# Graph kernel: first norm's sums merged by TensorE; second norm dealt over the last 52 steps of the second pass

## The chip, the core and the metric

The kernel runs on one core of a Trainium2 chip. The metric is device microseconds of one launch, the median of the runs made. PE is TensorE, DVE is VectorE, ACT is ScalarE, POOL is GpSimd, SP is SyncE.

## The reference

Two graph layers over 6250 nodes of 128 features and 206,250 edges sorted by their target, each followed by a residual sum and a layer norm:

```python
x = layernorm(x + gat(x, w1, w2, a, src, dst))       # attention, softmax over each target's edges, 8 heads
x = layernorm(x + mix(x, edge_weight, (src, dst)))   # weighted mean of the sources, mixed in at 0.3

def mix(x, weight, edges):
    enhanced = segment_sum(x[src] * weight[:, None], tgt)
    counts = maximum(segment_sum(weight, tgt), 1e-8)
    mask = (counts > 1e-8)[:, None]
    return x * (1 - 0.3 * mask) + enhanced / counts[:, None] * (0.3 * mask)
```

## The kernel before

Edges are cut into 1612 tiles of 128, nodes into NT = 49 tiles. A step handles one pair of edge tile and node tile; from one step to the next one of the two goes on by one, and 1664 steps (104 groups G of K = 16, each of J = 4 batches of B = 4) cover all pairs. Because an edge tile or the node tile advances at each step, node tile t has had its last step by step 1611 + t, whatever the edges are. The node tile of a step is read from a table into registers.

**First pass** (`weave`, called for all groups): rows of the table are gathered by POOL, logits and the softmax are made, and `sums` on PE (L710) and `add` on DVE (L1225) sum them into `acc`, which has two halves, for even and odd steps.

**First norm** (`final0` on POOL and DVE, 7 chunks of CT = 7 node tiles): POOL's `merge` (L503) adds the halves of `acc` of a chunk. DVE's `scales0` makes the reciprocals of the softmax's denominators (L1309, L1311, L1313), `scale_sums0` (L1338) scales the merged sums into `work`; the sum with x is made by DVE for even chunks (`add_x0`, L1346) and by POOL for odd ones (L515). Then `statistics` (L1370, and L1376 for the mean and variance), ACT's root (L976), DVE's `factors` (L1383, L1385), and ACT's seven normalizations (L981) and a rounded copy of the chunk (L985, the high half of `x1_parts`; DVE's `low`, L1433, makes the low half). The memory of `x1_parts` is that of `acc`. SP writes each normalized chunk to the table in memory. `x1_parts` and the later `picks` take the places of `acc` and of the first 28 tiles (4 chunks) of `x_sb`.

**Second pass** (`weave1` on DVE, `sums1` on PE, `gather` on POOL): POOL issues one indirect DMA for each edge tile (L539) into a ring of 64 places, 1412 in all; the last batch of every second group up to group 100 (50 batches) is not gathered but made by PE from `x1_parts` and one-hot `picks` (`share`, L803), which DVE (L1442) and ACT (L948, L951) make. For each step PE multiplies (L784) with a matrix `S`, DVE adds the sum into `acc1` (`add1`, L1470) and makes S for the same step of the next group (`flag1`, L1449). SP counts the batches that have landed (L448), and PE waits for the edge tiles of its batch by that count. POOL waits before each batch for the sums of the batch that lies 3 behind it (L536). Nothing of the last norm starts before the last sum.

**Second norm** (`final1`): after its last gather POOL adds the halves of `x1_parts` into `x_sb` for all chunks (L551), since `picks` has overwritten part of it, and multiplies chunks 1 to 6 of the sums by their share (L557). DVE makes the shares (`scales1`, L1320 to L1327) and the first chunk's product (L1329), then for each chunk mixes (`mix_x1`, L1357), takes the statistics and the factors. ACT takes roots and normalizes, and SP writes each chunk out (L461), the last 106 rows by a DMA of their own (L462).

Each engine runs its instructions in the order in which they are written.

Of the kernel before, what the change touches and what calls it, by code (L numbers as in the profile page):

```python
# [30 lines left out]
def graph_kernel(nc, x, src, dst, edge_weight, w1, w2, a, out):  # L31
# [42 lines left out]
    LEAD = NT // B + 1  # L74
    assert FULL_LAPS % 2 == 0
# [4 lines left out]
    ALIGN = 32  # L80
    assert NT % OHS == 0 and BEHIND == 3 and J == 4 and max(b - a for a, b in zip(CUTS, CUTS[1:])) <= OHS
# [13 lines left out]
    with ctx:  # L95
# [9 lines left out]
        def sems(names):  # L105
# [91 lines left out]
        fin = rows[:, :, :].rearrange("p k w -> p (k w)")[:, 2 * CT * C:2 * CT * C + 6 * NT].rearrange("p (i t) -> p i t", i=6)  # L197
# [11 lines left out]
        turn_banks = quarters[0:3] + [xT_bank]  # L209

# [27 lines left out]
        raw_zero, raw_in, raw_turn, turned_ps, src_turned, place_made, fin_even = sems(  # L238
            "raw_zero raw_in raw_turn turned_ps src_turned place_made fin_even")
# [10 lines left out]
        x1_out, out_done, ones_set, acc1_zero = sems("x1_out out_done ones_set acc1_zero")  # L250
# [98 lines left out]
        def _(sp):  # L349
# [100 lines left out]
            for rnd, (table, done) in enumerate(((x1_rows, x1_out), (out, out_done))):  # L450
# [5 lines left out]
                for c in range(CHUNKS):  # L456
                    sp.wait_ge(fin_done[rnd], (c + 1) * CT)
# [9 lines left out]
        def _(pool):  # L467
# [33 lines left out]
            def merge(c):  # L501

                pool.tensor_tensor(acc[:, chunk(c), 0, 0:C], acc[:, chunk(c), 0, 0:C], acc[:, chunk(c), 1, 0:C], ALU.add) \  # L503
                    .then_inc(fin_merged[0], 1)

            def final0():

                merge(0)
                merge(1)
                for c in range(CHUNKS):  # L510
                    if c + 2 < CHUNKS:
                        merge(c + 2)
                    if c % 2 == 1:
                        pool.wait_ge(fin_w[0], c + 1)
                        pool.tensor_tensor(x_sb[:, chunk(c), :], x_sb[:, chunk(c), :], work[:, 1], ALU.add).then_inc(fin_x[0], 1)  # L515
# [33 lines left out]
            pool.wait_ge(pick_used, SHARED * NT)  # L549
            for c in range(CHUNKS):  # L550
                pool.tensor_tensor(x_sb[:, chunk(c), :], x1_parts[:, chunk(c), 0, :], x1_parts[:, chunk(c), 1, :], ALU.add) \  # L551
                    .then_inc(fin_merged[1], 1)
            pool.wait_ge(fin_small[1], 5)
            for c in range(1, CHUNKS):
                if c >= 2:
                    pool.wait_ge(fin_x[1], c - 1)
                pool.tensor_tensor(work[:, c % 2], acc1[:, chunk(c), 0:C],  # L557
                                   fin[:, 5, chunk(c)].rearrange("p (t o) -> p t o", o=1).to_broadcast([P, CT, C]),
                                   ALU.mult).then_inc(fin_w[1], 1)
# [3 lines left out]
        def _(pe):  # L563
# [181 lines left out]
            weave(last_group(3), spreads=False, chain=False, middle=False)  # L745


# [4 lines left out]
            tr.then_inc(turned_ps, 1)  # L752

# [17 lines left out]
            def sums1(G):  # L771
                places(G)
                rest = leads(G)
                for j in range(J):
# [12 lines left out]
                    share(G, j)  # L787

# [30 lines left out]
        def _(act):  # L819
# [143 lines left out]

            for rnd in range(2):
                if rnd == 1:
# [6 lines left out]
                    groups1(act, weave1)  # L972
                for c in range(CHUNKS + 1):
# [15 lines left out]
        def _(dve):  # L989
# [315 lines left out]
            def scales0(part, n):  # L1305

                v = fin_small[0]
                den = acc[:, part, :, C:WX]
                dve.tensor_tensor(den[:, :, 0, :], den[:, :, 0, :], den[:, :, 1, :], ALU.add).then_inc(v, 1)  # L1309
                dve.wait_ge(v, n + 1)  # L1310
                dve.tensor_scalar(den[:, :, 0, :], den[:, :, 0, :], 1e-30, None, ALU.max).then_inc(v, 1)  # L1311
                dve.wait_ge(v, n + 2)
# [223 lines left out]
```

## Time and profile before

| | |
|---|---|
| median of 3 runs | 4071.18 us (4071.1 to 4074.68) |
| the profiled execution | 4073.97 us, span 4072.2 us |
| mean granted TensorE clock | 0.957 of full |
| busy: PE, DVE, ACT, POOL | 3372.6, 3445.1, 2812.0, 3003.8 us |
| first norm, from the last sum to the first gather | 2195.8 to 2250.7 us |
| second pass, from the first gather to the last sum | 2250.7 to 4023.9 us |
| second norm and the last write | 4023.9 to 4072.2 us |

Times in the rows are microseconds from the start of the span. A group of instructions with a count has the time from the first one's start to the last one's end. The time in square brackets is how long the engine stood idle before it, and who ended that. A granted clock of 1.00 is TensorE's 2.4 GHz, 0.50 is 1.2 GHz.

### The profile page before, as it was taken

What the parts mean: (1) busy time and instruction counts of PE and PEld (TensorE: products, weight loads), DVE (VectorE), ACT (ScalarE), POOL (GpSimd) and SP (SyncE); (2) the same over time, 40 slices, a digit from 0 to 9 for tenths busy, and PEclk for the clock granted to TensorE, in tenths of its full rate; (3) what the DMA queues carried; (4) which work ended last, traced back from release to release, by engine and by line L of the source; (5) the groups of instructions that cost most, each with busy time, mean ns of one, the idle gap of its engine ahead of it and who ended that gap; (6) DMA issues with size and microseconds to landing.
All of it is one profiled execution on the core that took longest, in us unless ns stands there. A gap on an engine that the chain in (4) does not pass through costs nothing.

```text
span 4072.2 us, 115056 instructions
## 1 busy us (share of the span) xinstructions
PE 3372.6 (83%) x24310; PEld 3082.4 (76%) x24311; DVE 3445.1 (85%) x11631; ACT 2812.0 (69%) x5830; POOL 3003.8 (74%) x3131
## 2 busy tenths in 40 slices
PE   6887777777787778777874899999999999999992
PEld 5776666666676666666663799999999999999882
DVE  5787887787788878887878899999999999999986
ACT  4655555555555555555553999999999999999872
POOL 6777777777777777777774677777777777777775
PEclk8999999999999999999996999999999999999995
DMA  7322222222222222222221222222222222222222
GB/s 160 65 59 59 59 59 59 60 60 59 60 59 60 60 60 59 60 59 60 59 59 37 74 61 61 61 61 61 59 61 61 61 61 61 61 61 61 61 56 56
DMA packets 224590, 253.42 MB, mean 62 GB/s; under 512 B 100945, under 2 KB 173650, under 8 KB 224258
## 3 DMA queue, kind: packets, MB, share of 16 engines
q0 software_dynamic: 99264, 211.16, 22.3%
q1 hardware_dynamic: 124994, 39.31, 4.1%
q14 instruction: 303, 2.48, 0.2%
q8 instruction: 29, 0.48, 0.0%
HBM read 238.61 MB, written 14.02 MB: 62 GB/s over the span
## 4 chain that ended last, share of the span: by engine, by line
POOL 27%; PE 25%; issue 21%; DVE 16%; DMA 5%; DVEq 4%; ACT 1%; POOLq 0%; SPq 0%; ACTq 0%
POOL rows L539 27%; PE psU L803 11%; PE psP L784 5%; DVE hj L1470 3%; PE psP L710 3%; DMA rows<-hi_rows,idx_g 3%; PE psU L657 2%; PE psU L661 2%; DVE S L1449 2%; DVE picks L1442 2%; DVE rows L1214 2%; DVEq L1470 1%; DVE acc L1225 1%; DVE weighted L1109 1%; DVE logits L1117 1%
## 5 line engine op out<-in xcount | busy, mean ns | idle before, releaser
L539 POOL DMA_INDIRECT rows<-hi_rows,idx_g x1664 | 1587.2, 954 | 509.6 <-issue 484.5
L539 POOL DMA_INDIRECT rows<-x_rows,idx_g x1412 | 1332.9, 944 | 445.3 <-issue 412.8
L803 PE MATMUL psU<-x_parts,picks 128*128 128x256 f32 x9800 | 1256.8, 284 | 65.1 <-DVE picks L1442 57.9
L803 PEld LDWEIGHTS psU<-x_parts,picks 128*128 128x128 f32 x9800 | 1184.6, 190 | 67.3 <-issue 58.1
L951 ACT ACTIVATE picks<-picks,one_col 128x512 fp32r<-128x512 f32 x1200 | 773.9, 708 | 0.0
L657 PE MATMUL psU<-rows,ident 128*128 128x272 f32 x1664 | 494.3, 421 | 305.5 <-DMA rows<-hi_rows,idx_g 273.3
L710 PE MATMUL psP<-rows,S 128*128 128x136 f32 x3328 | 533.0, 298 | 137.8 <-DVE acc L1225 121.6
L784 PE MATMUL psP<-rows,S 128*128 x3328 | 562.7, 304 | 94.0 <-DVE hj L1470 44.7
L657 PEld LDWEIGHTS psU<-rows,ident 128*128 128x128 f32 x1664 | 292.9, 196 | 408.7 <-DMA rows<-hi_rows,idx_g 222.5
L784 PEld LDWEIGHTS psP<-rows,S 128*128 128x128 f32 x3328 | 472.8, 195 | 157.1 <-issue 138.1
L710 PEld LDWEIGHTS psP<-rows,S 128*128 128x128 f32 x3328 | 446.7, 198 | 190.3 <-DVE acc L1225 165.0
L1449 DVE SCALAR_TENSOR_TENSOR S<-psC,neg_local_g,weight_g 128x128 f32<-128x128 f32 x1680 | 576.6, 344 | 0.0
L1470 DVE TENSOR_TENSOR hj<-hj,psP 128x129 f32 x1664 | 473.8, 285 | 111.1 <-PE psP L784 55.6
L846 ACT ACTIVATE S<-neg_iota,neg_local_g 128x128 f32<-128x128 f32 x1680 | 530.2, 386 | 8.1 <-DVE small L1100 8.1
L1225 DVE TENSOR_TENSOR acc<-acc,psP 128x136 f32 x1664 | 441.9, 286 | 81.7 <-DVE acc L1225 28.6
L661 PEld LDWEIGHTS psU<-hj,ST 128*128 128x128 f32 x3328 | 455.0, 193 | 34.6 <-issue 0.5
L661 PE MATMUL psU<-hj,ST 128*128 x3328 | 459.6, 282 | 0.3 <-issue 0.3
L1109 DVE SCALAR_TENSOR_TENSOR weighted<-psU,a_relu 128x512 f32<-128x512 f32 x416 | 286.3, 688 | 203.1 <-PE psU L661 191.0
L948 ACT ACTIVATE picks<-weighted,neg_node_id 128x512 fp32r<-128x512 f32 x600 | 409.0, 716 | 69.5 <-PE psU L803 64.3
L857 ACT ACTIVATE ST<-psT 128x512 f32<-128x512 f32 x417 | 243.1, 583 | 305.3 <-PE psT L636 282.5
L948 ACT ACTIVATE picks<-logits,neg_node_id 128x512 fp32r<-128x512 f32 x600 | 410.4, 716 | 40.2 <-PE psU L803 34.9
L1442 DVE TENSOR_TENSOR picks<-weighted,psC 128x512 fp32r<-128x512 f32 x625 | 422.8, 677 | 9.9 <-PE psU L803 9.9
(176 smaller groups left out, 3483.2 us busy)
## 6 DMA issues: line engine op xcount, KB each, us to landing
rows<-hi_rows,idx_g POOLq DMA_INDIRECT x1664
rows<-x_rows,idx_g POOLq DMA_INDIRECT x1412
starts<-starts_flat SPq DMA_DIRECT2D x832, 8.0 KB
starts<-starts_flat SPq DMA_DIRECT2D x832, 0.1 KB
ST<-edge_rows SPq DMA_DIRECT2D x50, 256.0 KB
through<-through_flat SPq DMA_DIRECT2D x208, 0.5 KB
hi_rows<-rows SPq DMA_DIRECT2D x12, 272.0 KB
x_rows<-x_sb SPq DMA_DIRECT2D x7, 448.0 KB, 3.0
```

Of the source, the lines that this page charges most:

```text
L539: pool.indirect_dma_start(rows[:, slot(G) + k, 0:width], None, table, bass.IndirectOffsetOnAxis(ap=idx_g[:, slot(G) // K if rnd == 0 else ...
L657: pe.matmul(U[:, 2 * i:2 * i + 2, 0:WX], ident[:, :], rows[:, s0 + 2 * i:s0 + 2 * i + 2, :], start=True, stop=True, skip_group_check=True)
L661: mm = pe.matmul(U[:, k, 0:WX], ST[:, j % 2, k * P:k * P + P], hj[:, ds(tile_of[j * B + k], 1), :], start=False, stop=True, skip_group_che ...
L710: mm = pe.matmul(psP[i][:, e * 256:e * 256 + WX], S[:, slot(Q) + k, :], rows[:, slot(Q) + k, :], start=True, stop=True)
L784: mm = pe.matmul(psP[i][:, e * 256:e * 256 + W1], S[:, slot(G) + k, :], rows[:, ds(place_of[k], 1), 0:W1], start=True, stop=True)
L803: mm = pe.matmul(U[:, e, :], picks[:, t % OHS, e * P:e * P + P], x1_parts_r[:, t, :, :].rearrange("p h c -> p (h c)"), start=(t == 0 and e ...
L846: op = act.activation(S[:, s0 + k, :], neg_iota[:, :], ACT.Square, scale=-1.0, bias=neg_local_g[:, parity(G), j * B + k:j * B + k + 1])
L948: act.activation(picks[:, t % OHS, :], shared_id[buf % 2], ACT.Square, bias=neg_node_id[:, t:t + 1]).then_inc(odd_square, 1)
L951: act.activation(picks[:, t % OHS, :], picks[:, t % OHS, :].bitcast(fp32), ACT.Relu, scale=-1.0, bias=one_col[:, :]) \
L1442: dve.tensor_tensor(picks[:, t % OHS, :], shared_id[buf % 2], psC[:, P + t:P + t + 1].to_broadcast([P, B * P]), ALU.is_equal) \
L1449: op = dve.scalar_tensor_tensor(out=S[:, slot(G) + k, :], in0=psC[:, 0:P], scalar=neg_local_g[:, parity(G), k:k + 1], in1=weight_g[:, pari ...
L1470: dve.tensor_tensor(at, at, psP[k // 2 % 2][:, k % 2 * 256:k % 2 * 256 + W1], ALU.add).then_inc(added1, 1)
```

## The change

- **First norm.** PE merges the halves of `acc`: per chunk 14 matmuls with the identity, two for each tile, summed in PSUM (`merged`, the banks of psU). DVE's `scales0` runs once over all 49 tiles, `scale_sums0` reads PSUM. POOL's seven merges go; POOL makes the sum with x for chunks 1 to 6, DVE for chunk 0. The 13 transposes of the source indices move ahead of PE's last `weave`.
- **Second norm.** `weave1` calls `final_tile(t)` at step 1611 + t. It mixes tile t - 7, takes the statistics of the tile before that, and at the ends of chunks makes variances, shares and factors. ACT multiplies the sums by the shares tile by tile (`share_sums`) and normalizes (`normalize1`) as soon as factors are there. What is left behind the last step is the last chunk's mixing and statistics, the last factors, and its normalization, four tiles by ACT and three by DVE.
- **x for the mix.** For chunks 0 to 3 PE adds the halves of `x1_parts` into PSUM (`merge_x1`, 14 matmuls a chunk): chunks 0 and 1 behind batches 400 and 402, chunk 2 behind 407, chunk 3 behind 408. Chunks 4 to 6 are read from `x_sb`, which nothing overwrote. POOL has nothing behind its last gather.
- The last group makes no flags and no indices for a group that does not exist.

```diff
             def final0():
-                merge(0)
-                merge(1)
-                for c in range(CHUNKS):
-                    if c + 2 < CHUNKS:
-                        merge(c + 2)
-                    if c % 2 == 1:
...
+                for c in range(1, CHUNKS):
+                    pool.wait_ge(fin_w[0], c + 1)
+                    pool.tensor_tensor(x_sb[:, chunk(c), :], x_sb[:, chunk(c), :], work[:, c % 2], ALU.add).then_inc(fin_x[0], 1)
...
-            pool.wait_ge(pick_used, SHARED * NT)
-            for c in range(CHUNKS):
-                pool.tensor_tensor(x_sb[:, chunk(c), :], x1_parts[:, chunk(c), 0, :], x1_parts[:, chunk(c), 1, :], ALU.add) \
-                    .then_inc(fin_merged[1], 1)
-            pool.wait_ge(fin_small[1], 5)
-            for c in range(1, CHUNKS):
...
+            pe.wait_ge(added, NS)
+            pe.wait_ge(src_turned, len(turn_banks))
+            for c in range(CHUNKS):
+                if c >= 2:
+                    pe.wait_ge(fin_w[0], c - 1)
+                for i in range(CT):
+                    for e in range(2):
+                        mm = pe.matmul(merged[c % 2][:, i * C:i * C + C], ident[:, :], acc[:, c * CT + i, e, 0:C], start=(e == 0), stop=(e == 1))
+                mm.then_inc(fin_merged[0], 1)
...
+            def merge_x1(c):
+                if c < 2:
+                    pe.wait_ge(share_rows, SHARED)
+                else:
+                    pe.wait_ge(fin_x[1], (c - 1) * CT)
+                for i in range(CT):
+                    for h in range(2):
+                        mm = pe.matmul(merged[c % 2][:, i * C:i * C + C], ident[:, :], x1_parts[:, c * CT + i, h, :], start=(h == 0), stop=(h == 1))
+                mm.then_inc(fin_merged[1], 1)
...
+            def share_sums(c):
+                act.wait_ge(fin_small[1], 5 * (c + 1))
+                for t in range(c * CT, c * CT + CT):
+                    act.activation(acc1[:, t, 0:C], acc1[:, t, 0:C], ACT.Copy, scale=f_share[:, t:t + 1]).then_inc(fin_w[1], 1)
...
+                    for c in range(CHUNKS):
+                        if c >= 1:
+                            root1(c - 1)
+                        share_sums(c)
+                        if c >= 1:
+                            normalize1(c - 1)
+                    root1(CHUNKS - 1)
+                    normalize1(CHUNKS - 1)
...
+            def mix_x1(t):
+                c, i = t // CT, t % CT
+                if i == 0:
+                    if c < LOST:
+                        dve.wait_ge(fin_merged[1], c + 1)
+                    dve.wait_ge(fin_small[1], 5 * (c + 1))
+                dve.wait_ge(fin_w[1], t + 1)
+                xt = merged[c % 2][:, i * C:i * C + C] if c < LOST else x_sb[:, t, :]
+                dve.scalar_tensor_tensor(out=x_sb[:, t, :], in0=xt, scalar=f_keep[:, t:t + 1],
+                                         in1=acc1[:, t, 0:C], op0=ALU.mult, op1=ALU.add).then_inc(fin_x[1], 1)
...
+            def final_tile(t):
+                c, i = t // CT, t % CT
+                if c >= 1:
+                    mix_x1(t - CT)
+                    if i >= 1:
+                        statistics1(t - CT - 1)
+                if c >= 2 and i == 1:
+                    factors(1, c - 2)
+                if i == CT - 1:
+                    if c >= 1:
+                        statistics1(t - CT)
+                        variances1(c - 1)
+                    scales1(c)
...
             def final1():
-                scales1()
-                for c in range(CHUNKS):
...
+                factors(1, CHUNKS - 2)
+                for t in range(NT - CT, NT):
+                    mix_x1(t)
+                    statistics1(t)
+                variances1(CHUNKS - 1)
                 factors(1, CHUNKS - 1)
+                dve.wait_ge(fin_rs[1], CHUNKS)
+                for t in range(NT - TAIL, NT):
+                    s, i = rstd[:, (CHUNKS - 1) % 2], t % CT
+                    op = dve.tensor_scalar(x_sb[:, t, :], x_sb[:, t, :], s[:, 1, i:i + 1], s[:, 2, i:i + 1], ALU.mult, ALU.add)
+                op.then_inc(fin_tail, 1)
...
                         add1(G, j * B + i)
-                        flag1(near(G, 1), j * B + i)
+                        if not ending:
+                            flag1(near(G, 1), j * B + i)
+                        if isinstance(G[0], int) and 0 <= number(G) * K + j * B + i - LAST < NT:
+                            final_tile(number(G) * K + j * B + i - LAST)
```

`scales1(c)` is five small operations on one chunk, `factors` two; `ending` is the last group; TAIL is 3, LAST 1611 and LOST 4.

## Rows read from the trace of the kernel before

**Rows 1.** POOL's waits, 2252 to 4012 us: waiter, releaser, total, times, longest.
```profile
POOL rows L539 <- issue: 412.1, 1349, 1.4
POOL rows L539 <- PE psP L784: 17.1, 56, 0.3
```
**Rows 2.** POOL's timeline: start, duration, instructions; first and last gather, the merges.
```profile
2250.71 0.96 POOL L539 DMA_INDIRECT rows<-x_rows,idx_g  x1 [14.21 <-DMA x_rows<-x_sb]
...
4013.72 0.94 POOL L539 DMA_INDIRECT rows<-x_rows,idx_g  x1 [0.31 <-issue]
4014.68 14.40 POOL L551 TENSOR_TENSOR x_sb<-x_parts 128x896 f32<-128x896 f32 x7
```
**Rows 3.** ACT's timeline in the first norm: first and last normalizations.
```profile
2217.95 2.80 ACT L981 ACTIVATE x_sb<-x_sb,rstd 128x128 f32<-128x128 f32 x7 [2.63 <-DVE rstd L1385]
...
2244.42 2.79 ACT L981 ACTIVATE x_sb<-x_sb,rstd 128x128 f32<-128x128 f32 x7
```
**Rows 4.** DVE's timeline in the first norm.
```profile
2196.09 1.95 DVE L1311 TENSOR_SCALAR acc<-acc 128x56 f32<-128x56 f32 x1
...
2206.17 0.33 DVE L1311 TENSOR_SCALAR acc<-acc 128x336 f32<-128x336 f32 x1
2206.54 2.25 DVE L1313 RECIPROCAL acc<-acc 128x336 f32<-128x336 f32 x1
2208.83 1.09 DVE L1338 TENSOR_TENSOR rows<-acc 128x896 f32<-128x896 f32 x1
...
2216.11 1.81 DVE L1385 SCALAR_TENSOR_TENSOR rstd<-mv,rstd 128x7 f32<-128x7 f32 x1
```
**Rows 5.** POOL's timeline in the first norm.
```profile
2195.89 9.89 POOL L503 TENSOR_TENSOR acc<-acc 128x896 f32<-128x896 f32 x4 [36.59 <-DVE acc L1225]
...
2218.99 2.07 POOL L515 TENSOR_TENSOR x_sb<-x_sb,rows 128x896 f32<-128x896 f32 x1 [1.10 <-DVE rows L1338]
```
**Rows 6.** PE's timeline at the end of the first pass and after its pause.
```profile
2188.49 6.40 PE L710 MATMUL psP<-rows,S 128*128 128x136 f32 x24 [2.16 <-DVE acc L1225]
2194.73 1.58 PE L751 MATMUL psU<-ident,hj 128*128 128x128 f32 x13
...
2255.81 4.69 PE L803 MATMUL psU<-x_parts,picks 128*128 128x256 f32 x24 [0.43 <-ACT picks L951]
2260.99 3.09 PE L803 MATMUL psU<-x_parts,picks 128*128 128x256 f32 x24 [0.48 <-ACT picks L951]
```
**Rows 7.** PE's timeline late in the second pass, a batch of four steps is x8.
```profile
3942.17 1.11 PE L784 MATMUL psP<-rows,S 128*128 x8
...
3966.86 2.08 PE L784 MATMUL psP<-rows,S 128*128 x8 [2.89 <-SPq L448]
...
4017.25 2.08 PE L784 MATMUL psP<-rows,S 128*128 x8 [3.42 <-SPq L448]
```
**Rows 8.** DVE's timeline at the start of a late group of the second pass.
```profile
4008.98 0.29 DVE L1470 TENSOR_TENSOR hj<-hj,psP 128x129 f32 x1 [0.43 <-DVE weight_g L1428]
...
4009.57 0.29 DVE L1470 TENSOR_TENSOR hj<-hj,psP 128x129 f32 x1
4009.77 0.34 DVE L1449 SCALAR_TENSOR_TENSOR S<-psC,neg_local_g,weight_g 128x128 f32<-128x128 f32 x1
```
**Rows 9.** DVE's timeline in the second norm, one chunk, and ACT's last row.
```profile
4036.49 1.89 DVE L1357 SCALAR_TENSOR_TENSOR x_sb<-x_sb,rows 128x128 f32<-128x128 f32 x7
4038.41 1.45 DVE L1370 BATCH_NORM_STATS2 stats<-x_sb 128x6 f32<-128x128 f32 x7
4039.90 0.58 DVE L1376 BATCH_NORM_AGGREGATE mv<-stats 128x2 f32<-128x6 f32 x7
4040.39 0.17 DVE L1383 RECIPROCAL rstd<-rstd 128x7 f32<-128x7 f32 x1
4040.59 0.17 DVE L1385 SCALAR_TENSOR_TENSOR rstd<-mv,rstd 128x7 f32<-128x7 f32 x1
...
4061.91 5.49 ACT L981 ACTIVATE x_sb<-x_sb,rstd 128x128 f32<-128x128 f32 x14
```

More of the change, by code:

```diff
@@ L74, in graph_kernel @@
     LEAD = NT // B + 1
+    LAST = ET - 1
+    TAIL = 3
     assert FULL_LAPS % 2 == 0
@@ L209, in graph_kernel @@
         turn_banks = quarters[0:3] + [xT_bank]
+        merged = [u[:, :, :].rearrange("p k w -> p (k w)") for u in psU]
         consts, memsets, fills, fills2 = sems("consts memsets fills fills2")
@@ L1316, in scales1 @@
-            def scales1():
-                v = fin_small[1]
-                top, part, inverse, keep, share = (fin[:, i, :] for i in range(1, 6))
-                dve.tensor_scalar(top, acc1[:, 0:NT, C], EPS_COUNT, None, ALU.max).then_inc(v, 1)
-                dve.tensor_scalar(part, acc1[:, 0:NT, C], EPS_COUNT, MIX, ALU.is_gt, ALU.mult).then_inc(v, 1)
-                dve.wait_ge(v, 2)
-                dve.reciprocal(inverse, top).then_inc(v, 1)
-                dve.wait_ge(v, 3)
-                dve.tensor_tensor(share, inverse, part, ALU.mult).then_inc(v, 1)
-                dve.tensor_scalar(keep, part, -1.0, 2.0, ALU.mult, ALU.add).then_inc(v, 1)
-                dve.wait_ge(v, 5)
-                dve.tensor_tensor(work[:, 0], acc1[:, chunk(0), 0:C],
-                                  share[:, chunk(0)].rearrange("p (t o) -> p t o", o=1).to_broadcast([P, CT, C]),
-                                  ALU.mult).then_inc(v, 1)
+                dve.wait_ge(v, 2)
@@ new lines, in statistics1, with variances1 @@
+            def statistics1(t):
+                c, i = t // CT, t % CT
+                dve.wait_ge(fin_x[1], t + 1)
+                if i == 0 and c >= 1:
+                    dve.wait_ge(fin_var[1], c)
+                dve.bn_stats(stats[:, i, :], x_sb[:, t, :]).then_inc(fin_stats[1], 1)
+            def variances1(c):
+                dve.wait_ge(fin_stats[1], (c + 1) * CT)
+                if c >= 2:
+                    dve.wait_ge(fin_done[1], (c - 1) * CT)
+                for i in range(CT):
+                    op = dve.bn_aggr(mv[:, c % 2, i, :], stats[:, i, :])
+                op.then_inc(fin_var[1], 1)
@@ L1351, in mix_x1 @@
                 if c == 0:
-                    dve.wait_ge(fin_small[1], 6)
+                    dve.wait_ge(fin_first, 1)
                 else:
-                    dve.wait_ge(fin_w[1], c)
-                for i in range(CT):
-                    xt = x_sb[:, c * CT + i, :]
-                    op = dve.scalar_tensor_tensor(out=xt, in0=xt, scalar=fin[:, 4, c * CT + i:c * CT + i + 1],
-                                                  in1=work[:, c % 2, i, :], op0=ALU.mult, op1=ALU.add)
-                op.then_inc(fin_x[1], 1)
@@ L1388, in final0 @@
             def final0():
-                scales0(chunk(0), 0)
+                scales0()
                 scale_sums0(0)
-                add_x0(0)
-                scales0(slice(CT, NT), 3)
+                add_first()
                 for c in range(CHUNKS):
```

118 lines of the change are left out of this document (68 added, 50 removed).

## The prediction

> **What bounds the kernel now.** I read the chain of waits first, then each engine's own timeline in the three stretches that the change touches. Busy shares are no help: DVE's 85% is the mean of a crowded second pass and of norms where it waits.
>
> In the second pass the chain names PE, DVE and POOL in turn, so the question is which of them can't be late without the end being late. POOL's waits answer it: between its first and last gather it stood idle 412 us "for nothing that the profile shows" and 17 us behind PE's sums, and of those none was longer than 0.3 us, the idle time it has between any two gathers [rows 1]. Its first gather starts at 2250.71 and the last ends at 4014.66 [rows 2]: 1764 us for 1412 gathers, 1.25 us each. POOL's stream is never held. So what comes before the first gather moves the whole second pass one for one, and what lies behind the last gather's rows is bare.
>
> These two stretches are 55 us (the first norm, 2195.8 to 2250.7) and 50 us (PE takes the last gathered rows at 4017.25 [rows 7], the span ends at 4072.2). Everything that can be won lies there, and in between only if the dealt work disturbs the stream.
>
> **First norm, before.** DVE and POOL slow each other at its start. POOL adds four chunks from 2195.89 in 9.89 us [rows 5]; meanwhile DVE's maximum over 56 numbers takes 1.95 us, while the same over 336 takes 0.33 us later [rows 4]. The first normalization starts at 2217.95, and seven of them end at 2247.21 [rows 3]: 22.1 us until ACT starts, then 29.3 us, 4.4 us between the starts of two chunks, for 2.8 us of normalizing each.
>
> **First norm, after.** PE's matmul of a step takes 1.11 / 4 = 0.28 us at the full clock and 2.08 / 4 = 0.52 us at half [rows 7]. 14 merging matmuls of nearly the same width: 3.9 us or 7.3 us a chunk. Which clock? PE ran its last 24 records at 0.27 us each and then 13 transposes at 0.12 us each [rows 6]: the granted clock, 0.55 before 2195, was 1.00 from 2195 to 2200. Busy PE gets it back in some 5 us at the start of the shares too, where 24 records took 4.69 us and the next 24 took 3.09 us [rows 6]. I take 3.9 us, since the merging starts one microsecond behind those sums.
> - First chunk merged at 2195.9 + 3.9 = 2199.8. Beside it `scales0` over all tiles: 0.5 + 0.4 + 2.6 (the reciprocal's 2.25 us for 336, scaled to 392) = 3.5 us [rows 4], hidden to within nothing.
> - Scaling 1.09 us [rows 4] and x's sum about as much, 2202.0. Then the second chunk's scaling (merged 2203.7, done 2204.8), statistics 2.0 us [rows 9], the third's scaling (merged 2207.6, done 2208.7), the second's statistics, factors 0.4: the first normalization starts at 2211.2 instead of 2217.95. Won: 6.8 us.
> - From there a loop on ACT and DVE: normalize 2.8, variances 0.6, factors 0.4, 3.9 us a chunk with the latencies, against 4.4. PE (3.9 us) and POOL's one addition a chunk (2.07 us [rows 5]) just keep up. Six intervals: 3.4 us won.
> - The transposes moved ahead of the last sums fit the 2.16 us in which PE waited for DVE [rows 6]; without that cover they cost 1.6 us. POOL's clearing of `acc1` stays behind its last addition and ahead of the table's landing.
>
> Sum: **10.2 us**. Bounds: if PE stayed at half clock, 7.3 us a chunk would set the pace, the last chunk merged at 2195.9 + 51.1 = 2247.0, normalized about 8.5 us later, 2255.5: a loss of 8.3. If the loop ran at ACT's own 2.8 + 0.9 + 0.2 us only and all else was free, 13 us won. One row stands for a hold: the factors took 1.81 us instead of 0.17, while POOL's 2.07 us addition ran [rows 4, 5]. In the new order statistics (2.0 us) lie between the start of that addition and the factors, so I charge nothing; at worst 1.9 us each, seven times.
>
> The Trainium skill, in SBUF — State Buffer (SBUF: two separate sides), says that VectorE and GpSimd take a shared pair of ports exclusively and one of them waits until the other's instruction is over. The 1.95 us against 0.33 agrees. By it the scaling, which now has one input in PSUM, would also escape every addition of POOL's, and the sum would be the same 10.2.
>
> **Second norm, before.** Behind the last sums: shares and the wait for POOL's 14.40 us of merges [rows 2], then seven chunks of mix 1.92, statistics 1.5, variances 0.5, factors 0.3, and ACT's end at 4067.40 [rows 9], then 4.8 us of writing.
>
> **Second norm, after.** Three things can set the end: the rows of the gathers, DVE's own work, PE's merges.
>
> DVE. A step now is the addition and the flags, 0.58 to 0.65 us (starts 0.20 apart, then 0.38 or more) [rows 8]. A dealt tile adds mix 0.28, statistics 0.21 (a seventh of the rows), and a seventh of variances 0.58, of five small operations of the shares (three dependent at 0.2, two behind them at 0.08: 0.75) and of the factors 0.35: 0.24 together [rows 9]. Some 0.1 of the time between steps is hidden by it. Together **1.25 us** a step with flags, 0.95 in the last group without them. The first seven dealt steps are nearly empty, so 30 full steps (1618 to 1647) and 12 without flags (1648 to 1659).
>
> When does it start? Batch 401 (its steps end at 1607) is taken at 3966.86 as its rows land [rows 7]; step 1618 is added near 3979.5. PE's merges of chunks 0 and 1 come in front of batches 401 and 403. At half clock they are 14.6 us and delay it by 8 us; if PE is back at full clock after 5 us of work, by 2.5. I take 2.5: 3982.
> - 30 x 1.25 = 37.5, and 1 us for the registers and casts at a group's start (0.43 of it bare [rows 8]): 4020.5.
> - The merges of chunks 2 and 3 stand in PE's queue before the sums of batches 408 and 409. PE is two pairs of steps ahead at most, 5 us of DVE's work; each merge at half clock with the next pair is 8.4 us, so DVE would wait 3 to 4 us each time; at full clock nothing. Between: 4 us. 4024.5.
> - Last group: 1 + 12 x 0.95 = 12.4, and four empty steps 1.2: 4038.1. The rows alone would allow 4021, so the last 17 us are DVE's.
> - Behind it: factors 0.4, seven times mix and its statistics in turn at 0.65 (each waits for the other), 4.5; variances 0.6, root 0.4, factors 0.4, four normalizations by ACT 1.7 (three by DVE beside them): 8.0. 4046.1. Writing 4.8: 4050.9.
>
> Won: 4072.2 - 4050.9 = **21.3 us**. ACT's share (0.4 us a tile and 0.4 to normalize, 5.9 us a chunk against DVE's 8.8) is hidden; without that cover it would wait at each chunk's first mix, 0.4 us. The writes of six chunks now lie beside the gathers. The PSUM-fed mixes I take at the flags' length. Bounds: 36 us won if DVE keeps up with the rows (then the end is 4021 + 1.5 + 8 + 4.8 = 4036), 8 us if a dealt tile costs 0.25 more and PE stays at half clock.
>
> **Sum.** 10.2 + 21.3 = 31.5 us. The profiled execution took 4073.97, so 4042.5; the median is 2.8 below it, so **4040**.
>
> **Rivals.**
> - The rows keep setting the end: the dealt work fits in the idle 18 us of DVE's last 42 us and the pipe's overlap. For it: DVE was busy only 0.6 us of each step there. Against: 1.25 a step is the gathers' own pace, with no room for what is already late. 10.2 + 36 - 1: 4026.
> - One half is weak: the first norm wins nothing (POOL's additions hold the factors, 1.6 us a chunk), or a dealt tile costs 0.25 us more by its waits, 10.5 us. 4050.
> - PE stays at half clock in all merges: first norm 8.3 lost, the dealt tail 5.5 + 3 later, so 12.8 won: 4067. The Trainium skill, in TensorE: Matmul & The Clock Gate (What's actually happening), has the throttled clock as the default that only activity releases; the 0.50 that the profile grants through the last 100 us agrees.
> - It ends slower: DVE's queue. Each dealt tile puts up to three waits for ACT and PE into the queue in front of the next addition, and PE may run only a pair ahead. If a dealt tile costs 1.4 us instead of 0.73, 42 tiles eat 28 us, and above 1.5 us the total is worse than before, some 4080. Nothing in the rows comes near it; mixes and statistics ran back to back.
>
> **Chances.** The forecast 0.52, rows set the end 0.15, one half weak 0.21, PE at half clock 0.07, DVE's queue 0.05. The forecast's own range is 4032 to 4048. The range for 8 in 10 leaves out half of each end: 4024 to 4058. A measurement of this kernel tells 0.2%, 8 us, from no change: faster 0.92, within it 0.04, slower 0.04.
>
> **What would show it.** Merges of the first norm near 3.9 us a chunk, POOL's first gather near 2240.5, 1.25 us a gather and no wait over 0.3. In the last 60 us DVE above nine tenths busy with 1.2 to 1.3 us from addition to addition, PE waiting for DVE. It is wrong if DVE waits there for PE's merges or for ACT, if the clock stays at 0.50 through the first norm, or if the first gather isn't earlier.

## The result, and the profile after

The changed kernel takes 4033.69 us (median of 4 runs, 4032.82 to 4034.34) against 4071.68 us (the kernel before, now with a fourth run): 38.0 us less, a ratio of 0.9906 with a 95% interval of 0.9893 to 0.9918. The forecast was 4040, its range 4024 to 4058. The direction, the place and both mechanisms held. Two terms were priced too high: PE's merging matmul, 2.2 us too much in the first norm, and the waits for PE's merges, 3.2 us too much in the second. Smaller errors go both ways and are listed below, and 2.6 us of the difference come from an earlier end of the first pass, which the forecast did not have.

The profiled execution took 4034.18 us, its span is 4032.4. One thing has to be known before two executions are compared: the end of the first pass wanders. With one and the same first pass it lay at 2195.80 us in the kernel before and at 2191.19 in the experiment that changes the second norm alone, and between 2189.33 and 2194.26 over the changed kernel and the ten experiments that share its first pass. So I compare stretches from one mark to the next: the first pass's last addition, the first gather, the end of the last gather, the end of the span. Inside these stretches kernels with the same code repeat to 0.1 us in the norm and to some 2 us in the stream.

| stretch | before | after |
|---|---|---|
| last addition of the first pass, at | 2195.80 | 2193.23 |
| from it to the first normalization | 22.15 | 13.12 |
| first normalization to the end of the last | 29.26 | 25.82 |
| last addition to the first gather | 54.91 | 42.43 |
| the stream, first gather to the end of the last | 1763.95 | 1765.28 |
| end of the last gather to the end of the span | 57.54 | 31.46 |

12.5 us in the first norm, 26.1 in the second, 1.3 lost in the stream and 2.6 from the earlier end of the first pass make the 39.8 us between the two spans. The last two are of the size by which executions differ.

**The first norm.** PE's timeline at the seam (start, duration, instructions, idle time before them in brackets), as the second and fourth stretch of [rows 6]:

```profile
2185.30 1.58 PE L736 MATMUL psU<-ident,hj 128*128 128x128 f32 x13
2187.62 1.32 PE L698 MATMUL psP<-rows,S 128*128 128x136 f32 x8 [0.74 <-DVE acc L1269]
2189.30 1.33 PE L698 MATMUL psP<-rows,S 128*128 128x136 f32 x8 [0.36 <-DVE acc L1269]
2190.97 1.35 PE L698 MATMUL psP<-rows,S 128*128 128x136 f32 x8 [0.34 <-DVE acc L1269]
2193.28 22.15 PE L747 MATMUL psU<-acc,ident 128*128 128x128 f32 x196 [0.96 <-DVE acc L1269]
```

The transposes now lie in PE's wait for DVE, the sums behind them take 1.33 us a batch, and the merges of all seven chunks are one row: 196 records are 98 matmuls, 0.226 us each, 3.2 us a chunk. The granted clock was 1.00 from 2185 to the merges' end. DVE's side, as [rows 4]:

```profile
2193.26 0.57 DVE L1353 TENSOR_TENSOR acc<-acc 128x392 f32<-128x392 f32 x1
2193.86 0.37 DVE L1355 TENSOR_SCALAR acc<-acc 128x392 f32<-128x392 f32 x1
2194.27 2.60 DVE L1357 RECIPROCAL acc<-acc 128x392 f32<-128x392 f32 x1
2196.91 1.09 DVE L1380 TENSOR_TENSOR rows<-psU,acc 128x896 f32<-128x896 f32 x1
2198.03 1.09 DVE L1388 TENSOR_TENSOR x_sb<-x_sb,rows 128x896 f32<-128x896 f32 x1
2199.84 1.09 DVE L1380 TENSOR_TENSOR rows<-psU,acc 128x896 f32<-128x896 f32 x1 [0.72 <-PE psU L747]
...
2217.49 0.17 DVE L1456 RECIPROCAL rstd<-rstd 128x7 f32<-128x7 f32 x1
2217.69 0.17 DVE L1458 SCALAR_TENSOR_TENSOR rstd<-mv,rstd 128x7 f32<-128x7 f32 x1
```

No row of DVE is stretched any more: the maximum over 392 numbers takes 0.37 us, with POOL idle, where 56 took 1.95 beside POOL's additions [rows 4], and the last step of each chunk's factors takes 0.17. The Trainium skill, in SBUF — State Buffer (SBUF: two separate sides), describes a pair of ports that some of VectorE's instructions and those of GpSimd take exclusively, the other waiting until the instruction is over; with that these rows agree. DVE waits for PE once, 0.72 us. ACT's rows, which answer to [rows 3], start at 2206.35 and then every 3.84 us on average:

```profile
2206.35 2.80 ACT L1025 ACTIVATE x_sb<-x_sb,rstd 128x128 f32<-128x128 f32 x7
...
2229.38 2.79 ACT L1025 ACTIVATE x_sb<-x_sb,rstd 128x128 f32<-128x128 f32 x7
```

**The stream.** POOL's waits in it (waiter, releaser, us in total, times, longest). As in [rows 1] it waits for PE, and four times for DVE's indices (so it did before, a line that [rows 1] leaves out), but never longer than the 0.3 us that also lie between two gathers without a wait (the 0.8 us, once, have no releaser):

```profile
POOL rows L538 <- issue: 409.2, 1341, 0.8
POOL rows L538 <- PE psP L780: 19.5, 64, 0.3
POOL rows L538 <- DVE idx_g L1497: 1.2, 4, 0.3
```

**The second norm.** DVE's timeline in a dealt stretch, two steps and the end of a chunk; [rows 8] show the bare step, [rows 9] the norm that lay behind the last sum:

```profile
3982.01 0.27 DVE L1544 TENSOR_TENSOR hj<-hj,psP 128x129 f32 x1
3982.20 0.34 DVE L1523 SCALAR_TENSOR_TENSOR S<-psC,neg_local_g,weight_g 128x128 f32<-128x128 f32 x1
3982.46 0.34 DVE L1399 SCALAR_TENSOR_TENSOR x_sb<-psU,scan_b,hj 128x128 f32<-128x128 f32 x1
3982.72 0.28 DVE L1408 BATCH_NORM_STATS2 stats<-x_sb 128x6 f32<-128x128 f32 x1
3982.92 0.27 DVE L1544 TENSOR_TENSOR hj<-hj,psP 128x129 f32 x1
...
3984.14 0.58 DVE L1416 BATCH_NORM_AGGREGATE mv<-stats 128x2 f32<-128x6 f32 x7
...
3985.15 0.17 DVE L1371 TENSOR_TENSOR below<-scan_b,scan_a 128x7 f32<-128x7 f32 x1
3985.23 0.17 DVE L1501 CAST neg_local_g<-neg_local 128x16 f32<-128x16 bf16 x1
3985.31 0.17 DVE L1502 COPY weight_g<-weight 128x16 f32<-128x16 f32 x1
3986.31 0.29 DVE L1544 TENSOR_TENSOR hj<-hj,psP 128x129 f32 x1 [0.83 <-PE psP L780]
```

From addition to addition 0.91 us; with the chunk's own work a seven (the seven steps that finish one chunk) takes 8.3 to 8.4 us where nothing disturbs it, 1.20 us a step. In the last group, without flags, additions follow at 0.65 us and a seven takes 7.05. The last wait shown, 0.83 us, is what PE's merges of chunks 2 and 3 cost. Behind the blocks of chunks 0 and 1 DVE waited 3.41 and 2.31 us, but nothing of that is left at the end: PE took the batches at 3967.99 and 3973.04 half a microsecond after SP had counted their rows (3967.49 and 3972.50), so there the rows still set the pace. DVE sets it from about 3977 on. The four blocks in PE's timeline are 4.70, 3.29, 4.68 and 3.29 us long; here are the last two:

```profile
3980.91 4.68 PE L802 MATMUL psU<-x_parts,ident 128*128 128x128 f32 x28
3985.43 1.06 PE L780 MATMUL psP<-rows,S 128*128 x8
3986.32 3.29 PE L802 MATMUL psU<-x_parts,ident 128*128 128x128 f32 x28
```

PE had been at half clock before, at 1.2 of its two levels of 1.2 and 2.4 GHz; the granted clock was 0.68 over the first of the two and 1.00 over the second: the block brings the clock back before it is through.

The last gather ended at 4000.94. DVE's last rows:

```profile
4017.72 0.17 DVE L1371 TENSOR_TENSOR below<-scan_b,scan_a 128x7 f32<-128x7 f32 x1
4017.98 0.29 DVE L1544 TENSOR_TENSOR hj<-hj,psP 128x129 f32 x1
4018.56 0.29 DVE L1544 TENSOR_TENSOR hj<-hj,psP 128x129 f32 x1 [0.29 <-DVE hj L1544]
4019.21 0.29 DVE L1544 TENSOR_TENSOR hj<-hj,psP 128x129 f32 x1 [0.36 <-DVE hj L1544]
4019.80 0.29 DVE L1544 TENSOR_TENSOR hj<-hj,psP 128x129 f32 x1 [0.29 <-DVE hj L1544]
...
4025.89 0.86 DVE L1485 TENSOR_SCALAR x_sb<-x_sb,rstd 128x128 f32<-128x128 f32 x3
```

The last dealt tile is done 17 us behind the last gather, far later than its rows need. Then come four additions for steps that no pair of tiles reaches, 2 us, and the last chunk. With nothing between them these four still start 0.58 to 0.65 us apart. That is the program's own order: each addition waits until the one before it is finished (`added1`), and only then does DVE's sequencer compute its address, two or three small operations of 40 to 57 ns. In no kernel here do two additions of the second pass start less than 0.57 us apart.

### The profile page after: what moved, and what is told of

Read it like the earlier page. It is cut to its first block, busy times and chain, and to the rows that moved or that the text cites. A ratio compares the mean times of both kernels' runs of the same rounds, so it can differ in the third digit from the quotient of the medians.

```text
span 4032.4 us, 115708 instructions
## 1 busy us (share of the span) xinstructions
PE 3397.7 (84%) x24618; PEld 3103.7 (77%) x24619; DVE 3420.2 (85%) x11636; ACT 2828.4 (70%) x5876; POOL 2968.7 (74%) x3114
## 4 chain that ended last, share of the span: by engine, by line
PE 29%; issue 21%; DVE 19%; POOL 18%; DVEq 6%; DMA 4%; ACT 1%; SPq 0%; POOLq 0%; ACTq 0%
POOL rows L538 18%; PE psU L819 12%; PE psP L780 6%; DVE hj L1544 5%; DMA rows<-hi_rows,idx_g 3%; PE psP L698 3%; PE psU L645 3%; DVE S L1523 3%; PE psU L649 3%; DVE rows L1258 2%; DVE picks L1516 2%; DVEq L1544 2%; DVE acc L1269 2%; DVE weighted L1153 1%; DVE logits L1161 1%
## 5 line engine op out<-in xcount | busy, mean ns | idle before, releaser
L780 PEld LDWEIGHTS psP<-rows,S 128*128 128x128 f32 x3328 | 468.7, 193 | 163.4 <-issue 145.7
L698 PEld LDWEIGHTS psP<-rows,S 128*128 128x128 f32 x3328 | 441.4, 195 | 188.5 <-DVE acc L1269 167.8
```

The costliest lines, as they stand in the source:

```text
L698: mm = pe.matmul(psP[i][:, e * 256:e * 256 + WX], S[:, slot(Q) + k, :], rows[:, slot(Q) + k, :], start=True, stop=True)
L780: mm = pe.matmul(psP[i][:, e * 256:e * 256 + W1], S[:, slot(G) + k, :], rows[:, ds(place_of[k], 1), 0:W1], start=True, stop=True)
```

## The experiments

The medians come from four sessions, in which the kernel before took 4071.7, 4070.6, 4070.1 and 4071.1 us; each ratio is to the before of its own session, and medians of different sessions are compared to a microsecond at best. The first pass's wandering is taken out by the stretches of this table. "Norm" is from the first pass's last addition to the first gather, "tail" from the end of the last gather to the end of the span.

| kernel | median, us | ratio to before, interval | norm | stream | tail |
|---|---|---|---|---|---|
| before | 4071.7 | | 54.91 | 1763.95 | 57.54 |
| changed | 4033.7 | 0.9906, 0.9893 to 0.9918 | 42.43 | 1765.28 | 31.46 |
| first norm alone | 4057.1 | 0.9967, 0.9955 to 0.9980 | 42.47 | 1763.19 | 57.52 |
| second norm alone | 4044.9 | 0.9939, 0.9923 to 0.9956 | 54.90 | 1763.93 | 31.98 |
| transposes back | 4035.1 | 0.9916, 0.9900 to 0.9933 | 44.80 | 1763.51 | 32.49 |
| no empty steps | 4030.2 | 0.9905, 0.9889 to 0.9922 | 42.46 | 1762.98 | 29.36 |
| no dealt statistics | 4028.0 | 0.9895, 0.9879 to 0.9912 | 42.44 | 1763.79 | 30.84 |
| rows late | 4030.0 | 0.9901, 0.9884 to 0.9917 | 42.41 | 1772.74 | 23.50 |
| double merges | 4049.7 | 0.9947, 0.9931 to 0.9964 | 61.37 | 1764.19 | 31.29 |
| ACT's flags | 4025.7 | 0.9891, 0.9874 to 0.9907 | 42.44 | 1763.81 | 27.42 |
| tile by tile | 4028.7 | 0.9898, 0.9881 to 0.9914 | 42.46 | 1763.92 | 29.45 |
| flags, tile by tile | 4024.0 | 0.9881, 0.9865 to 0.9898 | 42.50 | 1764.30 | 23.69 |
| the same, no dealt statistics | 4020.8 | 0.9875, 0.9859 to 0.9892 | 42.45 | 1763.99 | 21.44 |
| all, staggered | 4022.1 | 0.9878, 0.9861 to 0.9894 | 42.48 | 1763.32 | 22.74 |

### Each half alone

The first norm's hunks on the kernel before, and the second norm's hunks on the kernel before:

```diff
+            for c in range(CHUNKS):
...
+                        mm = pe.matmul(merged[c % 2][:, i * C:i * C + C], ident[:, :], acc[:, c * CT + i, e, 0:C], start=(e == 0), stop=(e == 1))
```

```diff
+                        if isinstance(G[0], int) and 0 <= number(G) * K + j * B + i - LAST < NT:
+                            final_tile(number(G) * K + j * B + i - LAST)
```

> The first norm's change alone, with the transposes ahead of PE's last sums; the second norm as before. Theory (POOL's gather stream is never held, so what is won ahead of it reaches the end whole): the first gather starts near 2235.7 instead of 2250.7 and the time is 15 us below before, near 4056.5, with the last gather 1764 us behind the first. Rival (PE, DVE or ACT set the pace of the second pass in part): the first gather is as early, but gathers are held and less than 10 us arrive, 4062 or more.

> The second norm's change alone, the first norm as before. Theory: from the end of the last gather to the end of the span 31.5 us instead of 57.5, and 1 us lost in the stream, so 25 us below before, near 4047. Rival (the two parts help one another, the earlier start being worth more with the dealt norm): 20 us or less, 4052 or more.

Both theories held. The first norm alone wins 12.4 us in its stretch and nothing elsewhere, the second 25.6 us in its own; the stream takes 1763 to 1764 us in both. By the medians they are 13.5 and 25.7 us below the before of their runs, 39.2 together against 38.0 for the whole change. So the halves add up, which is what a stream that is never held must give.

### The transposes back behind the sums

```diff
+            weave(last_group(3), spreads=False, chain=False, middle=False)
             pe.wait_ge(raw_turn, 1)
...
             tr.then_inc(turned_ps, 1)
-            weave(last_group(3), spreads=False, chain=False, middle=False)
```

> The changed kernel with the 13 transposes back behind PE's last sums. Theory (moved ahead, they keep PE busy through its wait for DVE, the granted clock rises before the last sums, and these run at 0.17 us a record instead of 0.27): the last sums take 6.4 us again instead of 5.0 with their waits, the last addition comes 2.6 us later, and the merges wait 1.7 us more for the source indices to leave the banks; 3.5 to 4.5 us above the changed kernel, near 4037.5. Rival (the earlier last sum comes from elsewhere, and only the transposes' own time counts): 1.6 us, near 4035.3, and the last sums at the rate of the changed kernel. Second rival (DVE's scales hide it): no change.

The norm's stretch grows by 2.4 us. The merges start later by that much, behind the transposes and ACT's copying out of the banks that the merges need:

```profile
2185.41 5.14 PE L698 MATMUL psP<-rows,S 128*128 128x136 f32 x20 [1.22 <-DVE acc L1269]
2190.76 0.73 PE L698 MATMUL psP<-rows,S 128*128 128x136 f32 x4 [0.20 <-DVE acc L1269]
2191.32 1.58 PE L737 MATMUL psU<-ident,hj 128*128 128x128 f32 x13
2194.83 5.37 PE L747 MATMUL psU<-acc,ident 128*128 128x128 f32 x46 [1.93 <-ACT src_idx L939]
```

Five of the six half batches of sums run at a granted clock of 0.57 here, over 5 us, much as before [rows 6]. On that half of the theory the runs don't agree: from the last rescaling to the last addition it is 8.24 us before, 7.93 here, but 6.55 in the kernel with the second norm alone, which has the transposes behind the sums too; the eleven kernels with the transposes ahead all show 6.53 to 6.56. So without them the clock may or may not be up in time, with them it was in every execution. The median is 1.5 us above the changed kernel's, or 2.5 us if each is taken against the before of its own session: less than the 3.5 to 4.5 expected, and within what the first pass's end wanders. Shown are the 2.4 us of the norm alone.

### What sets the end of the second norm

Four runs ask whether it is the rows or DVE.

```diff
-                        add1(G, j * B + i)
+                        if not (ending and j * B + i >= USED):
+                            add1(G, j * B + i)
```

`USED` is 12, the first step of the last group that no pair of tiles reaches.

> The changed kernel without the four steps behind step 1659, which no pair of tiles can reach: PE makes no sums and DVE no additions for them. Theory (DVE's own queue sets the end): DVE's four additions from 4017.98 to 4020.00 go, and the end comes 2.0 us earlier, near 4031.7. Rival (the end hangs on the last rows' sums or on ACT's normalizations, beside which the additions lie): less than 0.5 us.

2.1 us off the tail, as the theory has it: work on DVE's queue, which the end waits for.

```diff
+                        if b + J >= EB:
+                            pool.wait_ge(id_made, SHARED)
+                            for i in range(8):
+                                pool.memset(ST[:, :, :], 0.0).then_inc(spare_set, 1)
+                                pool.wait_ge(spare_set, i + 1)
                         gather((0, b // J), min(J, EB - b))
```

> The changed kernel with eight chained clearings of an unused buffer by POOL ahead of its last three batches of gathers, some 8 us. Theory (DVE takes the last batches about 10 us after their rows have landed): the last gather ends 8 us later, the stretch from there to the end shrinks by as much, and the time stays at the changed kernel's within 1 us. Rival (the rows still set the end): 8 us more, near 4041.5.

POOL's clearings took 8.03 us, and the tail shrank by 8.0. Stream and tail together are 1796.2 us against 1796.7 in the changed kernel: nothing of the 8 us reaches the end, to within the 2 us by which streams differ. The last three batches of rows have that much slack: the gathers no longer set the end.

```diff
+                if t < NT - CT:
+                    dve.sem_inc(fin_stats[1], 1)
+                    return
                 dve.bn_stats(stats[:, i, :], x_sb[:, t, :]).then_inc(fin_stats[1], 1)
```

> The changed kernel without the 42 statistics (BATCH_NORM_STATS) of the tiles dealt over the steps; only the last chunk has its own, so the other chunks are normalized with stale numbers. Theory (DVE's own queue sets the end from about step 1624 on): 42 x 0.20 = 8.4 us less work on DVE's queue, of which up to the rows' arrival may come back, and from the last gather's end to the end of the span about 23.5 us instead of 31.5. Rival (the rows or ACT set the end, DVE's work lies beside them): 30 us or more.

A miss: the tail is 30.8 us, where 23.5 was expected. 8.4 us of DVE's data path are gone and 0.6 us arrived. (The edit leaves a semaphore instruction in the place of each statistic; what that costs, this run can't tell.) The steps with flags did get quicker, from 0.91 us between additions to 0.71. The trace shows where the gain went. At the first step behind chunk 2's end DVE waits for PE, longer than in the changed kernel:

```profile
3983.78 0.29 DVE L1547 TENSOR_TENSOR hj<-hj,psP 128x129 f32 x1 [1.69 <-PE psP L780]
```

And in the last group additions still come every 0.58 to 0.66 us, with nothing between a mix and the next addition, and DVE waits there three times for PE, 1.7 us in all, PE running at a granted clock of 0.50 (the changed kernel waits 0.84 us there):

```profile
4003.12 0.29 DVE L1547 TENSOR_TENSOR hj<-hj,psP 128x129 f32 x1
4003.32 0.34 DVE L1399 SCALAR_TENSOR_TENSOR x_sb<-x_sb,scan_b,hj 128x128 f32<-128x128 f32 x1
4003.70 0.29 DVE L1547 TENSOR_TENSOR hj<-hj,psP 128x129 f32 x1
```

So "DVE's queue" was too coarse. The next runs separate its parts. In the first, ACT makes the flags for groups 102 and 103 behind its last picks, and DVE makes none; this kernel and the four below it in the table leave the empty steps out too, so their tails are read against 29.36 us.

```diff
+                            op = act.activation(S[:, g % RING * K + k, :], neg_iota[:, :], ACT.Square, scale=-1.0,
+                                                bias=late_local[:, n:n + 1])
...
+                            op = act.activation(S[:, g % RING * K + k, :], S[:, g % RING * K + k, :], ACT.Relu,
+                                                scale=late_weight[:, n:n + 1], bias=weight[:, g * K + k:g * K + k + 1])
...
-                        if not ending:
+                        if not flagged:
                             flag1(near(G, 1), j * B + i)
```

> The kernel without the empty steps, and in it ACT makes the flags of the last two groups while it idles behind its last picks: 28 flags of two operations each, 0.77 us, 21.6 us of ACT's 29 idle ones; DVE makes none of them. Theory (DVE's queue sets the end, a flag is 0.26 us on it): 28 x 0.26 = 7.3 us off, from the last gather's end to the end of the span 29.4 - 7.3 = 22 us, until the rows set the end in part; near 4023.5 to 4025. Rival (ACT's flags come late for PE, or the shares behind them on ACT do): PE or DVE waits for ACT near step 1632, and 3 us or less are won.

ACT did its part, 20 us of flags done 9 us before its first share is asked for. The tail shrank by 1.9 us, not 7.3. DVE gets through chunk 2 sooner and then stands at PE's block:

```profile
3981.49 0.29 DVE L1578 TENSOR_TENSOR hj<-hj,psP 128x129 f32 x1 [2.87 <-PE psP L794]
...
3985.51 0.29 DVE L1578 TENSOR_TENSOR hj<-hj,psP 128x129 f32 x1 [0.81 <-PE psP L794]
```

```profile
3975.07 5.76 PE L816 MATMUL psU<-x_parts,ident 128*128 128x128 f32 x28
```

Counted from the end of the last gather, chunk 3's shares are made at -6.5 us in the changed kernel, at -6.9 without the empty steps, which lie behind it, and at -6.8 here, with the flags off DVE; without the dealt statistics it was -5.9. So the kernels with less work on DVE reach chunk 3 no sooner. In this one the time is PE's: DVE waited 3.7 us for it.

### The merge blocks, dealt tile by tile

```diff
+                    for t in range(2 * CT, LOST * CT):
+                        if isinstance(G[0], int) and number(G) * J + j == (LAST + t) // B:
+                            merge_tile(t)
...
-                return (LAST + (c - 1) * CT + CT + 3) // B
```

> The kernel without the empty steps, with PE's merges of chunks 2 and 3 dealt tile by tile behind the sums of the batches 403 + t / 4 instead of in two blocks of 14 matmuls behind batches 407 and 408. Theory (with DVE at full work the two blocks cost DVE only the 0.8 us wait that the trace shows): from the last gather's end to the end 29.4 - 0.8 = 28.6 us. Rival (PE's matmuls between the sums delay every pair's sums): 30 us or more.

> ACT's flags and the tile-by-tile merges together. Theory (the flags were worth 7 us of DVE's queue, but in their run DVE met PE's merge block of 5.76 us and waited 2.9 + 0.8 us for it, and for rows before; the block, not DVE, set when chunk 3 could be mixed): 27.4 - 3.5 = 24 us from the last gather's end to the end. Rival (what is missing of the flags' 7 us is lost to the rows' arrival or to DVE's own sequencer): 26.5 us or more.

Alone, the tiles in place of the blocks change nothing (29.45 us against 29.36, where 28.6 was expected; chunk 3 at -6.9): with the flags on it, DVE is as late as the blocks are. The wait behind the block, 0.83 us in the changed kernel, was only 0.35 us in the kernel without the empty steps, so there was little to win. With ACT's flags the tiles are worth 3.7 us, 27.42 to 23.69, as expected, and chunk 3's shares are made at -10.4. PE's rows show matmuls and sums by turns, the longest run of merges 2.77 us:

```profile
3974.10 2.77 PE L814 MATMUL psU<-x_parts,ident 128*128 128x128 f32 x12
3976.66 1.09 PE L794 MATMUL psP<-rows,S 128*128 x4
3978.53 0.83 PE L794 MATMUL psP<-rows,S 128*128 x4 [0.77 <-DVE hj L1586]
3979.20 1.95 PE L814 MATMUL psU<-x_parts,ident 128*128 128x128 f32 x16
```

The first row ran at a granted clock of 0.50, 0.46 us a matmul, twice the 0.226 of the first norm. Two limits of nearly the same height lay over each other; either lowered alone gives 0 to 2 us, both 5.7.

> The kernel with ACT's flags and tile-by-tile merges, without the statistics of the 42 dealt tiles and, unlike the earlier run, without any semaphore instruction in their place; chunks 0 to 5 are normalized with stale numbers. Theory (DVE's queue is bound by its sequencer as much as by its data path: an addition follows an instruction by 0.38 us or more whatever lies between): between additions of the last group 0.58 us instead of 0.65, so 0.07 us a tile in the last 12 steps, and 2 to 3 us in all. Rival (the data path alone): 0.20 us a tile, 6 us or more in the tail, unless the rows stop it.

Its edit is the omission of the dealt `bn_stats`, with `variances1` waiting for the last chunk's alone. The tail is 21.44 us, 2.25 less, inside the theory's 2 to 3. A seven of the last group takes 6.6 us instead of 7.0, 0.06 us a statistic, where its own row says 0.28. The expectation's reason, that an addition follows any instruction by 0.38 us or more, is not what the rows show: behind a statistic it follows by 0.20. What holds is the distance from addition to addition, 0.58 us or more whatever lies between. Addition, mix and statistic take 0.65 us by their starts, addition and mix alone would take 0.46 and wait for the 0.58; so a statistic costs 0.07 in a step without flags, and 0.20 in a step with flags, where the distance is above 0.58 anyway (0.91 and 0.71).

### Twice the merges in the first norm

```diff
-                    for e in range(2):
-                        mm = pe.matmul(..., start=(e == 0), stop=(e == 1))
+                    for n, e in enumerate((0, 0, 1, 1)):
+                        mm = pe.matmul(..., start=(n == 0), stop=(n == 3))
```

> The changed kernel with each of the first norm's merging matmuls made twice into the same sum (the merged sums come out doubled), which is PE at half speed for that stretch: 28 matmuls of 0.226 us, 6.3 us a chunk against ACT's 3.84. Theory (at 3.2 us a chunk PE keeps ahead of ACT, at 6.3 it would set the pace): the first gather comes 42.4 + about 12 = 54 us after the first pass's last addition, and the whole of it reaches the end, near 4046. Rival (DVE and ACT have room for it): under 5 us more.

One row holds it:

```profile
2192.61 44.04 PE L747 MATMUL psU<-acc,ident 128*128 128x128 f32 x392 [0.96 <-DVE acc L1269]
```

At 6.3 us a chunk PE sets the pace as expected, but the price is 18.9 us, not 12: the first normalization alone comes 9.4 us later, because the second and third chunk's scaling stand in DVE's queue ahead of the first chunk's statistics and factors and wait for PE. The stream and the tail are those of the changed kernel, so the whole of it reaches the end. 6.3 us a chunk is close to PE at half clock (14 x 0.46 = 6.5 us). The norm is then 6.5 us longer than the kernel before's, 61.37 against 54.91, where the rival "half clock" had it 8.3 longer: that rival was priced about right in the first norm.

### All together

The last chunk's mixes and statistics staggered, four of seven tiles normalized by DVE:

```diff
-    TAIL = 3
...
+    TAIL = 4
...
                 for t in range(NT - CT, NT):
                     mix_x1(t)
-                    statistics1(t)
+                    if t > NT - CT:
+                        statistics1(t - 1)
+                statistics1(NT - 1)
```

> ACT's flags, tile-by-tile merges, and in the last chunk each statistic behind the next tile's mix, and four of the last seven tiles normalized by DVE and three by ACT. Theory (a mix and its statistic in turn cost 0.58 us, staggered 0.48, so 0.6 us; one tile less on ACT 0.4 us): 1 us below the kernel without these two. Rival (the end waits for DVE's four tiles instead): no gain.

1 us off the tail, as the theory has it. The kernel takes 4022.1 us, 0.9878 of before (0.9861 to 0.9894): 11 us better than the changed kernel by the medians, and 8.7 us in the tail, which is the surer figure.

## Why the prediction held, point by point

- **POOL's stream is never held, so the first norm's gain arrives whole.** Shown: 1763 to 1765 us in every kernel whose gathers were left alone, with first gathers between 2231.8 and 2253.9, and by the doubled merges, whose 18.9 us arrive whole.
- **First norm, 10.2 us.** Measured 12.5. The start was to win 6.8 us and won 9.0, the loop 3.4 and won 3.4. (The forecast's own figures, 4.4 against 3.9 us over six intervals, make 3.0 to 3.1; the 3.84 us measured makes 3.4, so this term is right by a slip.) The mis-sized term is PE's merging matmul: 0.28 us, taken from the sums' rows, whose operands are addressed through registers and which stand in batches with waits between; in one unbroken row it took 0.226 at the same clock. Which of these makes the difference is not shown. With 3.2 us a chunk instead of 3.9 the second and third scaling wait for PE 0.72 us and nothing.
- **The clock.** Granted at 1.00 for all the merges, as taken; the alternative was priced about right by the doubled merges.
- **The transposes' cover.** Their 1.6 us were hidden, and they keep PE busy through its wait. Without the cover they cost 2.4 us, not 1.6, since ACT's copy stands behind them. That they come with the full clock in the last sums was not forecast; 2.6 us of the measured gain are of this kind or chance, and no run tells which.
- **POOL's additions don't hold the factors.** Seven factors took 0.17 us. But the row that the prediction took for such a hold was misread: 1.81 us from 2216.11 on lie beside a merge of POOL's, not beside its 2.07 us addition, which starts at 2218.99 only [rows 4, 5]. The merges are gone from POOL. And as the prediction had it, the factors come behind the addition; only in the first chunk does the end of one (2204.14 to 2206.23) lie beside them, and there the step that had been held overlaps it by 0.1 us. What a full overlap would cost is not shown.

```profile
2212.03 5.86 POOL L503 TENSOR_TENSOR acc<-acc 128x896 f32<-128x896 f32 x2
```

- **DVE sets the end of the dealt norm, not the rows.** Shown by the late rows and by the empty steps. But not DVE alone: 8.4 and 7.3 us of its work taken away brought 0.6 and 1.9 us, as PE's block stood right behind. The dealt step was put at 1.25 us and took 1.20, without flags 0.95 and took 1.01. DVE was busy for 0.89 of the time from 3977 to 4020, a little less than the nine tenths given as a sign.
- **PE's merges, 4 us of waits.** The mis-sized term of the second norm: 0.83 us. DVE waiting there for PE's merges was given as a sign of being wrong; it did wait, but for less than forecast. The blocks were priced at 7.3 us, half clock throughout, and took 4.7 and 3.3, since the clock came back in the first of a pair and stayed for the second. The mechanism is right all the same: once DVE is quicker the blocks cost 3.7 us.
- **The last chunk, 8.0 us, and writing, 4.8.** 7.5 and 4.9.
- **Second norm, 21.3 us.** Measured 25.6 to 26.1. Counted from the first gather, step 1618 came 0.3 us later than forecast (1731.6 us against 1731.3). The stretch from there to the last group took 37.8 us instead of 42.5, 3.2 of it by the merges and 1.5 by the steps themselves. The last group with its empty steps took 15.0 us instead of 13.6. So errors of both signs lie in this sum. (The bound's sum, 4021 + 1.5 + 8 + 4.8, is 4035.3 and not 4036.)
- **One thing of the dealt step was misread**: a tile's price on DVE was made of the durations of its rows. For a statistic that is 0.20 us, which holds in a step with flags; in a step without them its absence gives back 0.07, because two additions never start less than 0.57 us apart.

## What to carry to other kernels

When a stretch is filled with work that used to lie behind it, look for the second limit before lifting the first: here DVE's work and a block on PE reached chunk 3 at the same time, and lifting either alone gave 0 to 2 us where both gave 5.7. A block of matmuls in front of sums that another engine waits for is better dealt in pieces. And compare executions by stretches between marks of the trace: the end of the first pass wandered by 4.9 us here, the stretch behind it by 0.1.

## What the runs showed that was not expected

- The end of the first pass wanders by 4.9 us over eleven kernels that have the same one; the norm behind it repeats to 0.1 us in the ten of them that share it.
- PE's 14 merging matmuls of a block took 3.29 us at a granted clock of 1.00 and 3.80 to 5.76 us where the block began at half clock. One of the twenty second blocks of a pair did not keep the clock: in the kernel with flags and tiles dealt it was granted 0.65 and took 4.92 us.
- Two additions on DVE that wait for one another and take their address from a register start at least 0.57 us apart, for 0.29 us of work; a statistic of 0.28 us between them costs 0.07 us.
